# Attention 1's loop reordered: four equal score tiles, unrolled loops, and two normalisations on GpSimd instead of VectorE

**Trace summary.** One profiled execution on the slowest core, in us unless ns is written; L12 is line 12 of the kernel. 1 busy time (PEld: TensorE's weight loads), 2 busy tenths in 40 slices (PEclk: granted clock), 3 DMA queues, 4 the chain that ended last, 5 costly groups with the idle time before them and its releaser, 6 DMA issues.

```text
span 540.1 us, 8207 instructions
## 1 busy us (share of the span) xinstructions
PE 386.9 (72%) x2240; PEld 289.1 (54%) x2241; DVE 329.1 (61%) x844; ACT 255.1 (47%) x645; POOL 167.4 (31%) x198
## 2 busy tenths in 40 slices
PE   2589999999894659999048878878885500999900
PEld 1447776778673218998025446446454400999800
DVE  4877878887856524454387887887889510344312
ACT  1057655665652134455055776776764200555400
POOL 5063424333311741110551322322320074111064
PEclk9969978987985788999658999999997555899965
DMA  8019300000000131102126000000000014010123
GB/s 257 28 47 379 150 0 0 0 0 2 1 1 1 44 109 38 39 0 61 49 78 280 0 2 0 1 0 0 0 0 1 1 49 126 17 39 15 46 75 95
DMA packets 27688, 27.38 MB, mean 51 GB/s; under 512 B 2232, under 2 KB 25487, under 8 KB 27151
## 3 DMA queue, kind: packets, MB, share of 16 engines
q1 hardware_dynamic: 25223, 22.16, 12.7%
q0 software_dynamic: 2048, 4.20, 2.5%
q10 hardware_dynamic: 392, 0.71, 0.5%
HBM read 17.17 MB, written 9.18 MB: 49 GB/s over the span
## 4 chain that ended last, share of the span: by engine, by line
PE 40%; issue 27%; POOL 13%; DVE 12%; ACT 3%; DMA 3%; POOLq 0%; SPq 0%; DVEq 0%; ACTq 0%
PE bank L450 9%; PE bank L439 8%; POOL xs L381 6%; PE bank L1142 5%; PE bank L1160 4%; POOL f_all L387 3%; PE bank L1126 2%; POOL dd L620 2%; POOL sq L615 2%; DMA consts<-in_consts 2%; PE bank L447 1%; ACT lnv L640 1%; PE bank L428 1%; DVE probs L888 1%; PE bank L1212 1%
## 5 line engine op out<-in xcount | busy, mean ns | idle before, releaser
L480 ACT ACTIVATE hidT<-bank,w_up 128x128 f32<-128x128 f32 x184 | 53.0, 368 | 87.5 <-PE bank L439 87.5
L450 PE MATMUL bank<-weights,hidT 128*128 x368 | 53.3, 287 | 0.0
L439 PE MATMUL bank<-xtT,w_up 128*128 128x128 f32 x368 | 52.2, 288 | 0.5 <-DVE xtT L499 0.3
L1160 PE MATMUL bank<-kblk,qT 128*128 128x385 f32 (+1 forms) x96 | 48.6, 594 | 0.9 <-issue 0.5
L439 PEld LDWEIGHTS bank<-xtT,w_up 128*128 128x128 f32 x368 | 47.9, 203 | 1.2 <-DVE xtT L499 0.6
L620 POOL TENSOR_TENSOR dd<-hT,nn 128x512 f32<-128x512 f32 x12 | 21.4, 1781 | 85.8 <-ACT nn L765 85.8
L450 PEld LDWEIGHTS bank<-weights,hidT 128*128 128x128 f32 x368 | 44.5, 191 | 3.1
L1142 PE MATMUL bank<-v_rows,pT 128*128 (+4 forms) x320 | 44.6, 274 | 2.1 <-ACT pT L657 1.5
L1142 PEld LDWEIGHTS bank<-v_rows,pT 128*128 128x128 f32 (+1 forms) x320 | 43.3, 207 | 3.9 <-ACT pT L657 1.8
L575 POOL TENSOR_TENSOR kblk<-kT_all,consts 128x1232 f32<-128x1232 f32 x16 | 36.2, 2262 | 23.7 <-DVE bo_row L834 18.2
L381 POOL DMA_INDIRECT xs<-xh_all,pos x32 | 31.1, 973 | 39.1 <-issue 31.0
(11 more groups left out here) (215 smaller groups left out, 833.8 us busy)
## 6 DMA issues: line engine op xcount, KB each, us to landing
weights<-in_wf SPq DMA_DIRECT2D x4, 2060.0 KB, 12.6
xs<-zero SPq DMA_DIRECT2D x2, 1472.0 KB, 8.5
ys<-tile_rows SPq DMA_DIRECT2D x4, 512.0 KB, 3.2
tile_rows<-xs SPq DMA_DIRECT2D x2, 960.0 KB, 6.7
tile_rows<-xs SPq DMA_DIRECT2D x2, 512.0 KB, 3.9
out<-f_all SPq DMA_DIRECT2D x4, 256.0 KB, 2.4
x_all<-in_x SPq DMA_DIRECT2D x1, 768.0 KB, 10.1
xh_all<-in_mask ACTq DMA_DIRECT2D x1, 616.0 KB, 5.8
```

Source lines behind the costliest of these rows:

```text
L439: last = nc.tensor.matmul(hidden(p, c), w_up[q][:, c * P:(c + 1) * P], xtT[p][:], start=True, stop=True)
L450: last = nc.tensor.matmul(y, hidT[1 - p][:, c, :], weights[:, bass.ds(e, 1), W_2 + c * D:W_2 + (c + 1) * D].rearrange("p o f -> p (o f)"), ...
L480: last = nc.scalar.activation(hidT[p][:, c, :], hidden(p, c), ACT.Silu if l else ACT.Relu, bias=w_up[q][:, W_B1 + c:W_B1 + c + 1])
L1160: nc.tensor.matmul(dst, qT[p][:], kblk[p][:, h0:h0 + n, :].rearrange("p h m -> p (h m)"), start=True, stop=True).then_inc(s_done, 1)
```

**Timings so far.**

| | before |
|---|---|
| median of 3 runs | 541.67 us |
| profiled execution, its own time | 541.95 us |
| its span | 540.1 us |
| PE, DVE, ACT, POOL busy | 386.9, 329.1, 255.1, 167.4 us |
| mean granted TensorE clock | 0.849 |

**Task.**

```python
x = x + attn1(layernorm(x), ctx, mask)      # 16 heads of 8, 77 keys: the loop that is changed
x = x + experts1(layernorm(x))              # inside: aff = row @ centroids.T picks one of 8 experts,
                                            # each expert normalises the row again, relu MLP 128-512-128
x = x + slot_attention(layernorm(x), ctx)   # 3 rounds with a GRU
x = x + experts2(x)                         # routed silu MLP

def attn1(q, kv, mask):
    Q, K, V = heads(q @ Wq + bq), heads(kv @ Wk + bk), heads(kv @ Wv + bv)
    scores = where(mask == 0, -1e9, Q @ K.T / sqrt(8))
    return merge(softmax(scores) @ V) @ Wo + bo
```

**Modification.** The three score pieces (6, 5, 5 heads) become four of 4 heads (308 columns), in four banks, and TensorE makes all four at the head of a step. The order of all five engines' steps is new, and so are the PSUM banks. VectorE's normalisations of xn and xh_all go to GpSimd; xin stays on VectorE. The three logarithms and three exponents of one column in a step become one of three columns each. Every hardware loop of the kernel is written out.

```diff
-HEAD_GROUPS = ((0, 6), (6, 5), (11, 5))
+QUADS = 4
+QH = H // QUADS
+QM = QH * M
-def skewed(eng, first, main, last, step, unroll=2):
-    lo, hi = main
-    for t in range(first, lo):
-        step(t, t % unroll)
-    with eng.Fori(0, (hi - lo) // unroll) as i:
-        for k in range(unroll):
-            step(i * unroll + (lo + k), (lo + k) % unroll)
-    for t in range(hi, last + 1):
-        step(t, t % unroll)
+def skewed(first, last, step, turn):
+    for t in range(first, last + 1):
+        step(t, t % turn)
...
 # GpSimd
+            def centred(dst, src, q, i):
+                return nc.gpsimd.tensor_scalar(dst, src, mv[q][:, i, 0:1], rstd[q][:, i:i + 1], ALU.subtract, ALU.mult)
+            def step(t, p):
+                if 0 <= t + 1 < B:
+                    need(pool, s_done, QUADS * t)
+                    nc.gpsimd.tensor_tensor(kblk[1 - p][:], ...).then_inc(kblk_ready, 1)
+                if 0 <= t + 2 < B:
+                    pool.wait_ge(r_ready, t + 3)
+                    need(pool, xnT_done, t + 1)
+                    centred(xn[p][:], x_all[:, t + 2, :], 1 - p, S_XN).then_inc(xn_ready, 1)
...
+                if 0 <= t - 4 < B:
+                    pool.wait_ge(r_ready, t + 3)
+                    centred(xh_all[:, t - 4, :], xin[p][:], 1 - p, S_XIN).then_inc(xh_ready, 1)
+                if 0 <= t - 3 < B: ... res_all
+                if 0 <= t - 1 < B: ... xbo
 # ScalarE: turned 0, oT, turned 1, exponents 0, xnT, xinT, turned 2, exponents 1 and 2, qT, aff, exponents 3, then
+                    act.wait_ge(mv_ready, moments_by(t))
+                    nc.scalar.activation(lnv[p][:], mv[p][:, :, 1:2].rearrange("p i o -> p (i o)"), ACT.Ln, bias=eps_ln[:]).then_inc(ln_ready, 1)
+                    act.wait_ge(ln_ready, t + 4)
+                    nc.scalar.activation(rstd[p][:], lnv[p][:], ACT.Exp, scale=-0.5).then_inc(r_ready, 1)
 # VectorE: rden, statistics of x, o_sb, xin, three of the pieces, x1, the fourth piece, the other statistics
+                    for r in range(QUADS - 1):
+                        largest(r)
+                        less(r)
...
+                    nc.vector.tensor_tensor(x1[p][:], wo_ps, xbo[p][:], ALU.add).then_inc(x1_ready, 1)
+                if 0 <= t < B:
+                    largest(QUADS - 1)
+                    less(QUADS - 1)
 # TensorE
+                if now:
+                    pe.wait_ge(q_ready, t + 1)
+                    pe.wait_ge(kblk_ready, t + 1)
+                    for r in range(QUADS):
+                        need(pe, sub_ready, QUADS * (t - 1) + r + 1)
+                        if r == 1:
+                            need(pe, aff_ready, t - 4)
+                        nc.tensor.matmul(bank[r][:, 0:QM], qT[p][:], kblk[p][:, r * QH:(r + 1) * QH, :].rearrange("p h m -> p (h m)"),
+                                         start=True, stop=True).then_inc(s_done, 1)
+                # then p_turn 0, p_turn 1, oT, p_value 0, xnT, wo, xinT, p_turn 2, p_value 1, q, aff, p_value 2
```

More of the change, by code:

```diff
@@ L267, in build @@
             sem(n) for n in ("v_done", "v_ready", "rows_cleared", "ctxn_copied", "vw_done", "vw_ready", "kq_ready"))
-        lnx_st, lnx_mv, lnx_ln, lnx_r, xn_ready = (sem(n) for n in ("lnx_st", "lnx_mv", "lnx_ln", "lnx_r", "xn_ready"))
+        lnx_st, xn_ready, mv_ready, ln_ready, r_ready = (sem(n) for n in ("lnx_st", "xn_ready", "mv_ready", "ln_ready", "r_ready"))
         xbo_ready, kblk_ready = sem("xbo_ready"), sem("kblk_ready")
@@ L279, in build, with moments_by @@
         consts2_ready, zeroed = sem("consts2_ready"), sem("zeroed")
+        def moments_by(t):
+            return sum((0 <= u + 3 < B) + (0 <= u - 2 < B) + (0 <= u - 3 < B) for u in range(-3, t + 1))
+        S_XN, S_X1, S_XIN = 0, 1, 2
+        xnT_ps, q_ps = bank[0][:, 0:P], bank[0][:, P:2 * P]
+        xinT_ps, aff_ps = bank[1][:, 0:P], bank[1][:, P:P + E]
+        oT_ps, wo_ps = bank[7][:, 0:P], bank[7][:, P:2 * P]
+        pT_bank = bank[4:6]
+        pv_ps = bank[6][:, 0:H * HV]
         class Layer:
@@ L379, in scatter @@
             pool.wait_ge(zeroed, 32)
+            if l == 0:
+                pool.wait_ge(xh_ready, B)
             for b in range(B):
@@ L457, in experts_tensor @@
             rows_turn(0, 0)
-            skewed(pe, 0, (3, 19), TILES, step, unroll=4)
+            skewed(0, TILES, step, 4)
         def experts_gpsimd(pool, l):
@@ L468, in experts_gpsimd @@
             pool.wait_ge(tiles_early, 16 * (l + 1))
-            skewed(pool, 0, (2, EARLY), EARLY - 1, step)
+            skewed(0, EARLY - 1, step, 2)
             pool.wait_ge(tiles_late, 16 * (l + 1))
-            skewed(pool, EARLY, (EARLY, 22), TILES - 1, step)
+            skewed(EARLY, TILES - 1, step, 2)
         def experts_scalar(act, l):
@@ L481, in step @@
                 last.then_inc(hid_ready, 1)
-            skewed(act, 0, (2, 22), TILES - 1, step, unroll=4)
+            skewed(0, TILES - 1, step, 4)
         def experts_vector(dve, l):
@@ L515, in experts_vector @@
             rows_turned(0, 0)
-            skewed(dve, 0, (2, 18), TILES, step, unroll=4)
-        SLOT_MAIN = (4, 12)
-        MAIN = (4, 12)
+            skewed(0, TILES, step, 4)
         CTX_BANKS = (4, 5, 7)
@@ L600, in _ @@
+                if 0 <= t - 3 < B:
+                    pool.wait_ge(xin_ready, t - 2)
+                    nc.gpsimd.tensor_tensor(res_all[:, t - 3, :], x1[1 - p][:], xin[1 - p][:], ALU.add).then_inc(res_ready, 1)
+                if 0 <= t - 1 < B:
+                    need(pool, x1_ready, t - 2)
+                    nc.gpsimd.tensor_tensor(xbo[1 - p][:], x_all[:, t - 1, :], bo_row[:], ALU.add).then_inc(xbo_ready, 1)
+            skewed(-2, B + 3, step, 2)
             scatter(pool, 0)
@@ L637, in _ @@
             nc.scalar.activation(ctx_n[:], ctxT_all[:], ACT.Square).then_inc(ctxsq_ready, 1)
[L638 to L642, removed]
-            def step(t, p):
[L645 to L667, removed]
@@ new lines, in turned @@
+            def turned(t, p, q):
+                n = (t - 1) * NT + q
+                slot, (lo, hi) = (1 - p + q) % 2, TURNS[q]
+                act.wait_ge(pT_done, n + 1)
+                need(act, pv_done, n - 1)
+                rows_q = CHUNK_ROWS[hi - 1]
+                if rows_q < P:
+                    nc.scalar.copy(pT[slot][0:rows_q, hi - 1 - lo, :], pT_bank[slot][0:rows_q, (hi - 1 - lo) * S:(hi - lo) * S])
+                    hi -= 1
+                nc.scalar.copy(pT[slot][:, 0:hi - lo, :], pT_bank[slot][:, 0:(hi - lo) * S].rearrange("p (i s) -> p i s", s=S)).then_inc(pT_ready, 1)
@@ new lines, in exponents @@
+            def exponents(t, p, r):
+                act.wait_ge(sub_ready, QUADS * t + r + 1)
+                part = probs[p][:, r * QH:(r + 1) * QH, :]
+                nc.scalar.activation(part, part, ACT.Exp).then_inc(exp_ready, 1)
+            def step(t, p):
+                now, before, after = 0 <= t < B, 0 <= t - 1 < B, 0 <= t + 1 < B
+                if before:
+                    turned(t, p, 0)
+                if 0 <= t - 2 < B:
+                    act.wait_ge(oT_done, t - 1)
+                    nc.scalar.copy(oT[p][:], oT_ps).then_inc(oT_ready, 1)
+                if before:
+                    turned(t, p, 1)
+                if now:
+                    exponents(t, p, 0)
+                if after:
@@ L686, in step @@
[L686 to L694, removed]
-                if not fixed or 0 <= t - 2 < B:
-                    rstd_of(t - 2, mv1_ready, mv1[p], lnv1[p], ln1_ready, rstd1[p], r1_ready)
@@ L697, in step @@
-                if not fixed or 0 <= t - 3 < B:
-                    rstd_of(t - 3, mv2_ready, mv2[1 - p], lnv2[1 - p], ln2_ready, rstd2[1 - p], r2_ready)
-                if not fixed or t + 3 < B:
-                    rstd_of(t + 3, lnx_mv, mv[1 - p], lnv[1 - p], lnx_ln, rstd[1 - p], lnx_r)
-                if fixed and t == -1:
+                    turned(t, p, 2)
+                if now:
+                    exponents(t, p, 1)
+                    exponents(t, p, 2)
+                if after:
+                    act.wait_ge(q_done, t + 2)
+                    nc.scalar.activation(qT[1 - p][:], q_ps, ACT.Identity, scale=HD ** -0.5, bias=bq[:]).then_inc(q_ready, 1)
@@ new lines, in step @@
+                if 0 <= t - 4 < B:
+                    act.wait_ge(aff_done, t - 3)
+                    nc.scalar.copy(aff_all[:, t - 4, :], aff_ps).then_inc(aff_ready, 1)
+                if now:
+                    exponents(t, p, 3)
+                if t < B + 3:
+                    act.wait_ge(mv_ready, moments_by(t))
+                    nc.scalar.activation(lnv[p][:], mv[p][:, :, 1:2].rearrange("p i o -> p (i o)"), ACT.Ln, bias=eps_ln[:]).then_inc(ln_ready, 1)
+                    act.wait_ge(ln_ready, t + 4)
+                    nc.scalar.activation(rstd[p][:], lnv[p][:], ACT.Exp, scale=-0.5).then_inc(r_ready, 1)
@@ L703, in step @@
+                if t == -1:
                     for c in range(3):
```

(190 more changed lines are left out.)

79 lines of the change are left out of this document (22 added, 57 removed).

**Effect.** New time over old: 0.973, so faster.

The kernel after takes 523.95 us, the median of 10 runs (522.27 to 526.36); the kernel before, over the 10 runs beside it, 539.94 us (533.81 to 545.19). The ratio is 0.973, 95% interval 0.9688 to 0.9772: 16 us less.

What follows compares the result with a forecast made beforehand. TensorE was taken to bound attention 1's loop: 9 us from fifteen shorter steps plus 1 to 3 us from unrolled loops, about 11 to 12 us less in sum, so 530 us, range 519 to 540.

Steps and rivals of the forecast that it cites:

- VectorE's long normalisation: Attention 1's loop: xh_all on VectorE, beside GpSimd's expanded K, takes 1.80 us against 0.34 on xn, holding up TensorE.
- The path: Attention 1's loop: every second step the waits pass through xh_all to xn, the maxima and the scores.
- VectorE's lighter load: Attention 1's loop: xh_all, xn and three memsets leave VectorE; it goes from 7.2 to some 5.3 us a step.
- TensorE's own pace: Attention 1's loop: 64 records took 10 us, so 47 make 7.3 us a step; 7.5 to 7.6 with additions.
- more records and gaps: TensorE, attention 1's loop: two more records a step and small gaps lift 7.3 us to 7.5 to 7.6.
- the prediction counted 9: Attention 1's loop: fifteen steps, each 0.6 us shorter, give 9 us.
- the written-out loops: All stages: unrolled loops remove TensorE's and VectorE's branches and register work, 1 to 3 us.
- The feared new hole behind the query: Attention 1's loop: scores wait on ScalarE's query copy; 0.9 us hole, 8.4 us a step, 545 us; no own chance.
- The ends of the loop: Start and end of attention 1's loop: said to stay as they are.
- GpSimd's two operations: GpSimd in attention 1's loop: two small operations gained, some 0.5 us each; it has room.

**Why the prediction was right in kind, and which terms were mis-sized.**

The main cause of the 16 us is one collision. In the kernel before, VectorE's second normalisation of the routed row was issued while GpSimd wrote the expanded K (2.25 us), and was held until that ended: 1.80 us instead of 0.35. VectorE's first subtraction came late by that, ScalarE's exponent and the copy queued behind it too, and TensorE stood idle for 0.8 us in every second step of the middle, with drops of its clock to the lower level besides. With one wait added to the kernel before, so that the expanded K starts behind both of VectorE's normalisations, and nothing else changed, it took 525.49 us instead of the 539.99 measured beside it (ratio 0.9766, 0.9693 to 0.9839); the kernel after takes 523.95. The change removes the collision twice over, and either way alone is enough: by the move (old order, loops written out, both normalisations on GpSimd: 524.56 us) and by the new order (the kernel after with both back on VectorE: 524.15 us).

- **That TensorE is the limit and VectorE's long normalisation keeps it above its own work: right.** It is the step from which the sum followed, and the kernel before with one wait added, at 525.49 us, shows it. The path was a little off: the prediction led it through the maxima to the scores, while TensorE's wait was at the transpose of o_sb, behind ScalarE's copy of the router's product.
- **VectorE's lighter load, put at 7.2 to 5.3 us a step: near in size, but not what pays.** Two steps of VectorE took 10.95 us, or 5.5 a step. The prediction saw the expanded K beside the long normalisation, but counted the move as work taken off VectorE. In the new order with both normalisations back, VectorE was busy 18.24 us of 20 and the time was 524.15 us. Moving just the held operation to GpSimd, loops written out, gave 535.46 us, since xn took its place and was held for 1.37 us.
- **TensorE's own pace, 7.5 to 7.6 us a step, was the mis-sized term: it is 6.80.** The prediction divided 10 us by 64 records in windows where the clock was 1.00. But TensorE was busy only 9.36 to 9.67 us of those, and the later one still held a wait for aff_all of 0.64 us. By the busy time alone, 47 records come to an estimated 6.9 to 7.1 us, and the 0.2 to 0.3 us added for more records and gaps did not show: the kernel after has no gaps and 143 records in 20 us. So the loop gave 20.8 us where the prediction counted 9. The total of 530 us came as near as it did in part by luck: 1 to 3 us counted for the written-out loops, which gave nothing, and the 1.4 us by which the loop's start and end grew made up for part of this.
- **Where 3.25 us in two steps went (16.85 to 13.60).** TensorE's idle time was 16.85 - 15.64 = 1.21 us, and a granted clock of 0.90 is 0.10 x 16.85 = 1.7 us of full speed lost. The other 0.35 us isn't told apart. The clock's share differs from run to run: with the loops written out, undisturbed steps took 7.84 us at a clock of 1.00, and that against 6.80 is 1.0 us a step, 15.6 us in fifteen, of the 20.8 us that the loop gave. That this is near the 16 us between the medians is in part chance, as the medians hold drops of the clock and the longer end too.
- **Written-out loops, counted at 1 to 3 us with no row behind it: nothing.** Alone they gave 540.64 us, ratio 1.0047 (1.0000 to 1.0093). From the router's onehot to the end, which holds the other stages' loops, 368.5 us became 368.6.
- **The feared new hole behind the query did not come.** Between 80 and 112 us the chain is TensorE's alone. The ends of the loop, said to stay, cost 1.0 us more.
- **GpSimd's two operations, put at 0.5 us, took 0.95 and 0.79.** It has room: 9.55 us busy of 13.60 in two steps.

Why the operation is held: the Trainium skill, page "SBUF — State Buffer", section "Who interferes with whom", states that a VectorE instruction with two SBUF inputs contends with a GpSimd instruction that reads SBUF, and that the order of issue decides which of the two is blocked. The traces agree: the normalisation reads its row and the broadcast root from SBUF, and where it was issued inside the expanded K it ended 0.14 us behind it (102.27 against 102.13 us in the kernel before, 99.61 against 99.47 with only xh_all moved). The subtraction, whose big input is in PSUM, took 0.64 us inside the expanded K (at 100.33 us with the wait added) and 0.64 us without it (at 103.12 us in the kernel before).

**What to carry to other kernels.**

When the same VectorE line takes 0.35 us in one place and 1.8 us in another, lay GpSimd's timeline beside it: if the long one ends with a GpSimd instruction, change which of the two is issued first before moving work. Moving only the held instruction hands the wait to the next one of its kind. For the pace of an engine without its holes, take its busy time over one step at full clock; a window's wall time still contains the holes. With the loops written out that busy time was 7.02 us, not far from the 6.80 us that a step then took in the kernel after.

**What was not expected of the hardware.**

- A wait of 0.77 us on TensorE in every step did not by itself bring the clock down: with the loops written out, two steps in a row with such a wait ran at 1.00, and after the next wait of the same length the clock stood at 0.62 over 8.95 us. A drop also came where the trace shows no hole: with both normalisations back on VectorE in the new order, TensorE was busy all the time from 60 to 116 us, and the granted clock, 1.00 up to 108 us, was 0.79 in the window from 108 to 116 us. What starts a drop is left open.
- GpSimd's subtract-and-multiply with two scalars a row takes 0.79 us for 128x128, its addition of two tensors of that size 0.45 us. Issued 0.07 us behind VectorE's xin it took 0.95 us, and xin its usual 0.35. Here GpSimd was the later one, which fits the order of issue; no run tested it.
